# The second scan's feed written over u in PSUM, with two buffers of u

## What was changed

The feed is no longer a buffer of its own. The multiplication by B reads u from PSUM and writes its result over it. The two banks that `feed` held become a second buffer of u, and even and odd units use the two in turn. TensorE, which waited for the feed of the unit before, now waits for the backward scan of the unit two before, the last reader of the buffer that it writes. VectorE's feed no longer waits for a backward scan.

```diff
-        ps_d, ps_u, feed = (m.banks("s_p" + t, 1, (P, 2 * N))[0] for t in ("d", "u", "feed"))
+        ps_d, ps_u = m.banks("s_pd", 1, (P, 2 * N))[0], m.banks("s_pu", 2, (P, 2 * N))
...
-                    wait(pe, fed, p)
-                    spread((ps_u[:, 0:N], ps_u[:, N:2 * N]), (2 * j + g, 2 * j + 8 + g), (j, j + 4),
+                    wait(pe, back_done, p - 1)
+                    bank = ps_u[v % 2]
+                    spread((bank[:, 0:N], bank[:, N:2 * N]), (2 * j + g, 2 * j + 8 + g), (j, j + 4),
                            parts_u[:, half]).then_inc(u_rep, 1)
...
-                    wait(dve, back_done, p)
-                    dve.tensor_tensor(feed[:], ps_u[:], bs[:, buf].rearrange("p i n -> p (i n)"),
+                    feed = ps_u[b]
+                    dve.tensor_tensor(feed[:], feed[:], bs[:, buf].rearrange("p i n -> p (i n)"),
                                       ALU.mult).then_inc(fed, 1)
```

## The computation

```python
xp, z = (xz[..., :DIN], xz[..., DIN:])
xs = jnp.concatenate([xp, xp[:, ::-1]], axis=0)
x_dbl = xs @ W_x
...
delta = jax.nn.softplus(dts + b_dt)

def step(hst, inp):
    d_t, u_t, B_t, C_t = inp
    dA = jnp.exp(d_t[:, :, None] * A)
    hst = dA * hst + (d_t * u_t)[:, :, None] * B_t[:, None, :]
    y_t = jnp.einsum('bdn,bn->bd', hst, C_t)
    return (hst, y_t)
...
_, ys = lax.scan(step, h0, scan_in)
ys = jnp.swapaxes(ys, 0, 1) + xs * Ds
y1, y2 = (ys[:M], ys[M:])
y = y1 + y2[:, ::-1]
```

## Baseline

| what | before |
| --- | --- |
| measured time, median of 3 | 2011.63 us (2010.33 to 2016.12) |
| time of the profiled execution | 2010.27 us |
| its span | 2008.3 us |
| mean granted TensorE clock | 0.928 |
| second scan, first feed to last feed | from 507.22 to 1254.34 us |
| VectorE busy, 601 to 1161 us | 543.91 of 560 us |
| TensorE matmuls busy, same stretch | 442.07 of 560 us |
| ScalarE busy, same stretch | 378.58 of 560 us |
| GpSimd busy, same stretch | 395.02 of 560 us |

### Profiler output for the unedited kernel

The page is one execution under the profiler, slowest core; times in us unless marked ns, Lnnn a source line. Parts: engine busy times, 40 slices in busy tenths (PEclk is TensorE's granted clock), DMA queues, the critical chain, the costliest instruction groups (busy, mean ns, idle before and its releaser), DMA issues. The chain is left out here.

```text
span 2008.3 us, 31048 instructions
## 1 busy us (share of the span) xinstructions
PE 1594.7 (79%) x9878; PEld 876.8 (44%) x9878; DVE 1585.5 (79%) x1549; ACT 1164.7 (58%) x1889; POOL 1168.3 (58%) x881
## 2 busy tenths in 40 slices
PE   4888787996777877787777776667889888888787
PEld 2555434884333333333333333234555554454333
DVE  3788745554899999999999999441889999999854
ACT  3444484334666666676666665275656666665356
POOL 0666501001567676767767775202999999999701
PEclk8999988997899999899989998776999999999898
DMA  4000000000344444444444445100000000000001
GB/s 135 2 0 0 1 0 1 1 1 1 63 89 90 90 87 94 84 94 85 93 84 91 92 88 95 39 1 0 1 1 0 0 0 0 0 0 0 8 4 42
DMA packets 23435, 78.21 MB, mean 39 GB/s; under 512 B 3792, under 2 KB 4816, under 8 KB 23120
## 3 DMA queue, kind: packets, MB, share of 16 engines
q0 software_dynamic: 18432, 67.12, 17.7%
q1 hardware_dynamic: 4944, 10.35, 1.8%
HBM read 8.25 MB, written 2.10 MB: 5 GB/s over the span
## 5 line engine op out<-in xcount | busy, mean ns | idle before, releaser
L1177 POOL TENSOR_TENSOR s_prod<-s_ahead,s_cs 128x1024 f32<-128x1024 f32 x128 | 309.7, 2419 | 208.8 <-DVE s_back L1154 153.7
L1712 POOL TENSOR_TENSOR r_prod<-r_state,r_cs 128x512 f32<-128x512 f32 x256 | 323.7, 1316 | 15.7 <-DVE r_state L1653 15.1
L1151 DVE TENSOR_TENSOR_SCAN s_ahead<-s_fore,s_pfeed 128x1024 f32<-128x1024 f32 x128 | 292.7, 2287 | 10.4 <-ACT s_fore L1073 3.9
L1154 DVE TENSOR_TENSOR_SCAN s_back<-s_aft,s_pfeed 128x1024 f32<-128x1024 f32 x128 | 289.5, 2262 | 0.0
L1640 DVE TENSOR_TENSOR r_feed<-r_pu,r_bs 128x512 f32<-128x512 f32 x256 | 164.9, 689 | 64.2 <-PE r_pu L1482 64.2
L1073 ACT ACTIVATE s_fore<-s_pd,s_aneg 128x896 f32<-128x896 f32 x128 | 130.1, 1016 | 135.9 <-PE s_pd L942 135.2
L1144 DVE TENSOR_TENSOR s_pfeed<-s_pu,s_bs 128x1024 f32<-128x1024 f32 x128 | 157.8, 1233 | 35.4 <-PE s_pu L942 22.6
L1605 ACT ACTIVATE r_decay<-r_pd,r_aneg 128x512 f32<-128x512 f32 x256 | 168.7, 687 | 25.2 <-PE r_pd L1482 24.9
L942 PE MATMUL s_pu<-s_partsu,selr 64*128 64x512 f32 x512 | 102.2, 479 | 102.0 <-DVE s_pfeed L1144 102.0
L1482 PE MATMUL r_pu<-r_parts,selr 128*128 128x512 f32 x512 | 162.7, 440 | 5.7 <-DVE r_feed L1640 5.7
L1653 DVE TENSOR_TENSOR_SCAN r_state<-r_decay,r_carry,r_feed 128x512 f32<-128x512 f32 x128 | 156.5, 1267 | 0.0
(11 more groups left out here) (255 smaller groups left out, 3357.7 us busy)
## 6 DMA issues: line engine op xcount, KB each, us to landing
s_ahead<-s_back POOLq DMA_DIRECT2D x128, 512.0 KB, 4.5
x_act<-in_x_dram SPq DMA_DIRECT2D x8, 256.0 KB, 5.6
out_dram<-x_act SPq DMA_DIRECT2D x16, 128.0 KB, 2.3
k_scan<-in_pack_scan_dram SPq DMA_DIRECT2D x1, 1600.0 KB, 10.7
k_fir<-in_pack_fir_dram SPq DMA_DIRECT2D x1, 1600.0 KB, 14.0
k_l<-in_pack_l_dram SPq DMA_DIRECT2D x1, 450.0 KB, 7.1
k_ln<-in_pack_ln_dram SPq DMA_DIRECT2D x3, 131.0 KB, 2.6
k_mlp<-in_pack_mlp_dram SPq DMA_DIRECT2D x2, 194.0 KB, 5.1
```

Of the source, the lines that this page charges most:

```text
L1151: dve.tensor_tensor_scan(ahead[:, v % 4], f, feed[:], 0.0, ALU.mult, ALU.add).then_inc(ahead_done, 1)
L1154: dve.tensor_tensor_scan(back[:, v % 4, ::-1], a[:, ::-1], feed[:, ::-1], 0.0, ALU.mult, ALU.add).then_inc(back_done, 1)
L1177: pool.tensor_tensor(prod[:, b], ahead[:, v % 4], cs[:, buf].rearrange("p i n -> p (i n)"), ALU.mult).then_inc(prod_done, 1)
L1712: pool.tensor_tensor(prod[:, v % 2, q], state[:, v % 2, q], cs[:, v % UNROLL // 4, q], ALU.mult).then_inc(multiplied, 1)
```

## On the chip

Run time went down by 1.3%.

| what | after |
| --- | --- |
| measured time, median of 5 | 1988.88 us (1983.95 to 1992.82) |
| kernel before, 5 runs beside it | 2016.12 us (2010.33 to 2016.57) |
| ratio, with its 95% interval | 0.9872 (0.9851 to 0.9894) |
| time of the profiled execution | 1983.95 us |
| its span | 1982.0 us (before 2008.3) |

By the ratio the kernel became 1.28% faster, 0.0128 x 2016.12 = 26 us; the two medians differ by 27.2 us. The spans differ by 26.3 us, and the second scan accounts for that: from its first feed to its last it takes 719.35 us where it took 747.12 us, 27.8 us less, while it starts 0.67 us later and what follows its last feed takes 0.8 us more. Over 127 repeats a unit takes 5.664 us instead of 5.883 us, 0.219 us less.

What follows compares the result with a forecast made beforehand. The prediction took VectorE to bound the second scan. Dropping the feed's wait on its own engine saves 0.18 us a unit, 23 us over 127 repeats: 2011.6 - 23 = 1989 us, range 1984 to 2000 us.

Steps and rivals of the forecast that it cites:

- VectorE sets the pace: Second scan: VectorE is the limit, with 5.78 us of work in a unit of 5.84 us.
- letting TensorE write u earlier buys nothing by itself: Second scan: TensorE already waits about 1 us a unit for the feed, so its earlier start only adds slack.
- 0.18 us a unit: Second scan: without its own-engine wait the feed starts 2.18 us after the backward scan's start, not 2.36 us.
- The term itself: Second scan, backward scan's start to next feed's start: 0.18 us less a unit, over 127 repeats 23 us.
- which it took as unchanged: Second scan, between feed and forward scan: the wait stays, since the data are needed; no gain counted.
- its strongest rival: Feed in the second scan: same-bank access stretches it to 1.6 us, adding 47 us, about 2036 us; chance of slower 0.06.
- a lead of 1.2 us: Second scan, units with projections in between: the second buffer lets TensorE run about one feed, 1.2 us, further ahead.
- make VectorE wait: Heavy units of a group of eight: VectorE might wait for the decays; half the gain lost would be 2000 us.

## Looking back

### Why the prediction was right, and where its size was off

**The main cause.** The kernel got faster because VectorE's feed no longer waits for VectorE's own backward scan of the unit before. With that one wait put back in the changed kernel it took 2013.15 us, at a ratio of 1.0001 (0.9988 to 1.0014) to the kernel before, and the whole gain of 1.28% was gone. In the second scan VectorE is busy nearly all the time (543.91 of 560 us before, 554.96 after), so each such wait is paid in full, 127 times. A wait of the same kind put where there was none, the backward scan's for the forward scan, brought the changed kernel to 2019.11 us, ratio 1.0026 (1.0014 to 1.0037).

What costs is waiting for the operation just ahead on the same engine, and not the number of waits. The backward scan has two waits, both for other engines, and starts 2.20 us after the start of the forward scan of 2.29 us, before its end. The feed of even units has one wait more than that of odd ones, for ScalarE's copies of B, and before the change it started 2.36 or 2.37 us after the backward scan's start in 56 of 63 even and 56 of 64 odd units; after it, 2.17 or 2.18 us in all but one.

**What paces the stage.** The prediction said that VectorE sets the pace and that letting TensorE write u earlier buys nothing by itself. That held. With TensorE held back until the feed, as before the change, the kernel still took 1989.64 us, ratio 0.9869 (0.9843 to 0.9896). With the lead kept and the feed's wait put back, nothing was gained (ratio 1.0001). TensorE's weight loads for u waited 84.6 us in 500 us before and 85.2 us after.

**The size of the gain.** The prediction took 0.18 us a unit: the feed would start 2.18 us after the backward scan's start, as closely as the backward scan follows the forward scan, instead of 2.36 us. The traces show these two numbers. It gave 23 us; the stage became 27.8 us shorter, and the kernel 26 us. The term itself was right: summed over the stage, the time from a backward scan's start to the next feed's fell from 300.4 to 277.4 us, by 23.0 us. (Nearly all feeds moved by 0.19 us; one waited 0.77 us for TensorE after the change, so that the mean is 0.18.) What the sum left out lies between the feed's start and the forward scan's, which it took as unchanged: 4.7 us less, from 166.9 to 162.1 us. Of these, 127 x 0.026 = 3.3 us are the feed itself, which fell from 1233 to 1207 ns; the other 1.4 us are less idle time before the forward scan (10.4 us in the whole stage before, 8.8 us after).

The prediction subtracted its 23 us from a kernel taken at 2011.6 us. Its ratio, 0.989, lies in the measured interval of 0.9851 to 0.9894. That the median, 1988.88 us, falls on the predicted 1989 us is partly luck: the kernel before ran at 2016.12 us beside it, and from there 23 us less would have been 1993 us.

**What the Trainium skill makes of it.** The page "VectorE: DVE Perf Modes", section "Two Vector instructions with no wait between them", says that an instruction with no wait is held until all earlier Vector instructions have finished if its operands start in another quadrant (a group of 32 partitions) than those before it. The traces agree as far as they go: all operands here start at partition 0, and where nothing on VectorE itself is waited for, the next operation starts 0.08 us before the last one ends (2.18 us after the start of a scan of 2.26 us). The same page's section "The DRAIN you can't avoid" says of chained copies that "the semaphore costs nothing extra here". Carried over to these operations, that would leave the kernel with the feed's wait put back at a ratio of about 0.987. It measured 1.0001, so here the measurement decides against it; no run here has chained copies.

**Working in place.** The prediction named as its strongest rival that reading and writing the same PSUM bank would stretch the feed from 1.23 to 1.6 us, for 2036 us. It did not: in place the feed took 1.21 us, and 1.23 us with the wait put back, as in the buffers of before.

**What the second buffer is for.** In place with a single buffer, TensorE can write u only after the backward scan, and VectorE waits for it: 2195.39 us in one run, 7.33 us a unit. TensorE's clock was lower too in that stage, 0.84 granted where the changed kernel had 0.96. The prediction gave the second buffer a further use, a lead of 1.2 us in the units in which projections run in between. With TensorE held back until the feed the kernel took 1989.64 us, so that lead has no measurable worth. Nor did those units make VectorE wait, as the prediction feared: from 600 to 1100 us no wait of VectorE for another engine stands in the trace after the change.

### What to carry to other kernels

On an engine that is busy nearly all the time, look for waits on its own earlier work: a wait that program order has almost met still cost about 0.2 us here, each time. Compare start to start of neighbouring operations on that engine, with such a wait between them and without; the difference is what a second buffer can win. The list of waits hardly shows it, since part of it is a gap without a named releaser (0.10 us here) and part is an overlap that is lost (0.08 us).

If the second buffer can be had by writing over an input that nobody else needs, it costs no space. It must really be a second one, since the single buffer written in place turned 2015 us into 2195 us.

### What was not expected of the hardware

An operation that starts only after the one before it has ended is itself longer by some 25 ns. The feed took 1207 ns without the wait for the backward scan and 1233 ns with it, working in place both times; the backward scan, with a wait for the forward scan, did the same: 2261 ns without it and 2286 ns with it. The wait need not be for VectorE itself. In the kernel with a single buffer the feed waits for TensorE and takes 1232 ns, and in the changed kernel the two feeds that waited for TensorE took 1.23 us and the 126 others 1.21 us.

A wait between the two scans cost more than the one between scan and feed. With the first, the kernel took 2019.11 us and the backward scan started 2.435 us after the forward scan's start on the mean instead of 2.203, 0.23 us more; with the second it took 2013.15 us and the feed started 2.374 us after the backward scan's start on the mean instead of 2.184, 0.19 us more. The scans' wait comes in two sizes, 2.38 us in most odd units and 2.49 us in most even ones, and why stays open.
